# Position projections by tile inside the attention's turns of a four-layer kernel

### What is the reference?

```python
x = x + _L0_ffn_ref(_layernorm(x, axis=-1), ...)      # S, B, H = 8, 512, 256

ln1 = _layer_norm(hidden_states, ln1_weight, ln1_bias)
qkv = jnp.einsum('sbh,oh->sbo', ln1, qkv_weight)        # 16 heads of 16, 4 key/value groups
scores = jnp.einsum('bgqsd,bgtd->bgqst', qb, kb) * scale
scores = jnp.where(causal, scores, jnp.finfo(scores.dtype).min)
ao = jnp.einsum('bgqst,bgtd->bgqsd', jax.nn.softmax(scores, axis=-1), vb)
h1 = hidden_states + jnp.einsum('sbh,oh->sbo', ao, proj_weight)
x = _layer_norm(h1, ln2_weight, ln2_bias)
# router: top 2 of 8 experts, capacity 1280 each
fc2 = jnp.einsum('ecf,efh->ech', jax.nn.gelu(jnp.einsum('ech,ehf->ecf', xt, moe_w1)), moe_w2)
```

### Which lines change?

`position_qkv` is gone. Its projections go one tile at a time (34 small steps in the order of the position tiles) into turns 0 and 1 of the attention, on TensorE and ScalarE. The two layer norms that follow each other are made as one, from the statistics of the first: the second norm's mean is zero and its scale follows from the first variance. Probabilities have two buffers. The softmax leaves out the masked quarter (rows 0 to 3 with columns 4 to 7). The last norm moves from VectorE to ScalarE, which also makes the residual. VectorE makes the products of row 7 alone; those of rows 1 and 2 go to GpSimd. The loops of the attention's turns and of the experts are written out.

```diff
@@ -143,7 +143,6 @@
             k.bidx = k.sb(c2, "bidx", [P, NT, 8], U32)
             with ExitStack() as c3:
                 k.QKV = k.sb(c3, "QKV", [P, NT, QKVW])
-                position_qkv(k)
                 position_attention(k)
             w = RetentionWeights(k, c2)
             expert_w = ExpertWeights(k, c2)
...
-        k.open_stage(ctx)
-        wqkv = k.sb(ctx, "wqkv", [P, KC, QKVW])
-        lnw, lnb = k.sb(ctx, "ln1w", [P, KC]), k.sb(ctx, "ln1b", [P, KC])
...
-    own_rows_s, own_rows_v = (1, 7), (2, 7)
+    own_rows_s, own_rows_v = (S - 1,), (S - 1,)
     score_units = units([s for s in range(S) if s not in own_rows_s])
     value_units = units([s for s in range(S) if s not in own_rows_v])
     own_scores, own_values = units(own_rows_s), units(own_rows_v)
     NU = len(score_units)
-    assert NU == len(value_units) == 9 and len(own_values) == 3
+    NO = len(own_values)
+    assert NU == len(value_units) == 10 and NO == len(own_scores) == 2
+    parts = ((0, S // 2, S // 2), (S // 2, S, S))
+    NI = TS * S
+    EARLY, FIRST = 16, 20
...
-        PR = k.sb(ctx, "a_PR", [P, S, S, NH])
+        PRs = k.sb(ctx, "a_PR", [P, 2, S, S, NH])
...
-        ownV = k.sb(ctx, "ownV", [P, 3, G, D])
+        ownV = k.sb(ctx, "ownV", [P, NO, G, D])
...
-        psH = [k.ps(ctx, f"o_psH{s}", [P, D]) for s in range(2)]
+        psH = [k.ps(ctx, f"o_psH{s}", [P, QKVW]) for s in range(2)]
+        psQ = k.ps(ctx, "q_psQ", [P, QKVW])
...
-            with eng.Fori(2, TS) as i:
+            for i in range(2, TS):
...
+        def token_tile(m):
+            return m // S + m % S * TS
+
+        def q_bank(m):
+            return (psQ, psH[0], psH[1])[m % 3] if m < EARLY else psQ
+
+        def micro_steps(i, s):
+
+            if i == 0:
+                return range(FIRST) if s == 0 else ()
+            if i == 1:
+                return range(FIRST + 2 * s, min(FIRST + 2 * s + 2, NI + 2))
+            return ()
...
             v = row(t, bt)[:, :, QG * HD + HD:].unsqueeze(2)
-            p = PR[:, s, t, :].rearrange("p (g j) -> p g j", g=NKV).unsqueeze(3)
+            p = PRs[:, bt % 2, s, t, :].rearrange("p (g j) -> p g j", g=NKV).unsqueeze(3)
...
                         s, t0, t1 = score_units[m]
+                        pool.wait_ge(q_copied, i * S + s + 1)
                         pool.wait_ge(s_summed, i * NU + m + 1)
                         pass_gate(k, pool)
                         for t in range(t0, t1):
-                            ins = score_product(nc.gpsimd, prodS[:, m % 3, t - t0, :], i, s, t)
+                            ins = score_product(nc.gpsimd, prodS[:, (i * NU + m) % 3, t - t0, :], i, s, t)
...
+            pe.sem_inc(own_used, NO)
+            for _ in range(14):
+                pe.matmul(psA[0][:, 0, :], k.ident[:, :], k.ident[:, :], start=True, stop=True)
+            pe.wait_ge(q_weights, 48)
+
+            def turned_in(m):
+                if m < EARLY:
+                    pe.wait_ge(xq_by_dve, m + 1)
+                else:
+                    pe.wait_ge(xq_by_act, m - EARLY + 1)
+                if m >= 2:
+                    pe.wait_ge(qt_evac, (m - 1) * KC)
+                for c in range(KC):
+                    mm = pe.transpose(psT[m % 2][:, c, :], XQ[:, m % 4, c * P:(c + 1) * P], k.ident[:, :])
+                mm.then_inc(qt_ready, 1)
+
+            def projected_in(m):
+                pe.wait_ge(qt_evac, (m + 1) * KC)
+                if m >= EARLY:
+                    pe.wait_ge(q_copied, m)
+                elif m >= 3:
+                    pe.wait_ge(q_copied, m - 2)
+                for c in range(KC):
+                    mm = pe.matmul(q_bank(m)[:, :], XQT[:, m % 2, c, :], wqkv[:, c, :], start=(c == 0), stop=(c == KC - 1))
+                mm.then_inc(q_ready, 1)
...
             def turn(i, entering, leaving, last):
+                if i == 1:
+                    pe.wait_ge(weights, 64)
+                    pe.wait_ge(q_copied, EARLY)
                 for s in range(S + 4):
+                    for m in micro_steps(i, s):
+                        if m < NI:
+                            turned_in(m)
+                        if 1 <= m <= NI:
+                            projected_in(m - 1)
...
-            act.wait_ge(weights, 64)
+            act.wait_ge(x_var_ready, 2)
+            nc.scalar.activation(roots[:, :, :], roots[:, :, :], ACT.Sqrt).then_inc(x_root, 1)
+            nc.scalar.activation(spare[:, :], k.mhalf[:, 0:1], ACT.Exp)
+            act.wait_ge(q_weights, 48)
+
+            def normed_in(m):
+                t = token_tile(m)
+                act.wait_ge(x_scaled, 2)
+                act.wait_ge(qt_ready, m - 3)
+                nc.scalar.activation(XQ[:, m % 4, :], k.X[:, t, :], ACT.Identity, bias=shifts[:, 1, t:t + 1],
+                                     scale=roots[:, 1, t:t + 1]).then_inc(xq_by_act, 1)
+
+            def turned_in(m):
+                act.wait_ge(qt_ready, m + 1)
+                if m >= 2:
+                    act.wait_ge(q_ready, m - 1)
+                for c in range(KC):
+                    nc.scalar.activation(XQT[:, m % 2, c, :], psT[m % 2][:, c, :], ACT.Identity, bias=lnqb[:, c:c + 1],
+                                         scale=lnqw[:, c:c + 1]).then_inc(qt_evac, 1)
+
+            def copied(m):
+                act.wait_ge(q_ready, m + 1)
+                nc.scalar.copy(k.QKV[:, token_tile(m), :], q_bank(m)[:, :]).then_inc(q_copied, 1)
+
+            def residual(j, s):
+                t = j + s * TS
+                act.wait_ge(x_scaled, 2)
+                nc.scalar.activation(k.HS[:, t, :], k.X[:, t, :], ACT.Identity, bias=shifts[:, 0, t:t + 1],
+                                     scale=roots[:, 0, t:t + 1]).then_inc(hs_made, 1)
+
+            def normed(j, s):
+                act.wait_ge(scaled, j + 1)
+                act.wait_ge(t_ready, j * S + s + 1)
+                act.wait_ge(row_stored[s % 4], j * 32 + (s // 4 * 16 + 16))
+                hs = k.HS[:, bass.ds(j + s * TS, 1), :].rearrange("p a c -> p (a c)")
+                nc.scalar.activation(XN[:, s % 4, :], hs, ACT.Identity, bias=shift[:, s:s + 1],
+                                     scale=rstd[:, s:s + 1]).then_inc(xn_ready, 1)
...
                 for s in range(S + 3):
+                    if last and s < S:
+                        normed(i - 2, s)
+                    for m in micro_steps(i, s):
+                        if EARLY <= m < NI:
+                            normed_in(m)
+                        if 1 <= m <= NI:
+                            turned_in(m - 1)
+                        if m >= 2:
+                            copied(m - 2)
+                    if leaving and s < S:
+                        residual(i - 1, s)
+                    if entering and s == S - 2:
+                        for part, (s0, s1, t1) in enumerate(parts):
+                            act.wait_ge(sub_ready, i * 2 + part + 1)
+                            x = PRs[:, i % 2, s0:s1, 0:t1, :].rearrange("p s t h -> p s (t h)")
+                            nc.scalar.activation(x, x, ACT.Exp, scale=0.25).then_inc(exp_ready, 1)
...
-                    if entering and s == S - 2:
-                        act.wait_ge(sub_ready, i + 1)
-                        nc.scalar.activation(PR[:, :, :, :], PR[:, :, :, :], ACT.Exp, scale=0.25).then_inc(exp_ready, 1)
...
+            def by_t(x, part):
+
+                s0, s1, t1 = parts[part]
+                return x[:, s0:s1, 0:t1, :].rearrange("p s t h -> p s h t")
+
+            def each(part):
+                s0, s1, t1 = parts[part]
+                return mx[:, s0:s1, :], [P, s1 - s0, NH, t1]
...
             def probabilities(j, ch):
-                dve.wait_ge(exp_ready, j + 1)
-                ch.step(nc.vector.tensor_reduce(mx[:, :, :], by_t_p, AX.X, ALU.add))
+                PR = PRs[:, j % 2, :, :, :]
+                for part in range(2):
+                    dve.wait_ge(exp_ready, j * 2 + part + 1)
+                    n = ch.mark(nc.vector.tensor_reduce(each(part)[0], by_t(PR, part), AX.X, ALU.add))
+                ch.after(n)
                 ch.step(nc.vector.reciprocal(mx[:, :, :], mx[:, :, :]))
-                nc.vector.tensor_tensor(by_t_p, by_t_p, bc(mx[:, :, :].unsqueeze(3), [P, S, NH, S]),
-                                        ALU.mult).then_inc(p_ready, 1)
-                dve.wait_ge(p_ready, j + 1)
+                for part in range(2):
+                    row, shape = each(part)
+                    nc.vector.tensor_tensor(by_t(PR, part), by_t(PR, part), bc(row.unsqueeze(3), shape),
+                                            ALU.mult).then_inc(p_ready, 1)
+                dve.wait_ge(p_ready, j * 2 + 2)
...
-                ch.step(nc.vector.tensor_tensor(hs, hs, psH[s % 2][:, :], ALU.add))
+                dve.wait_ge(hs_made, j * S + s + 1)
+                ch.step(nc.vector.tensor_tensor(hs, hs, psH[s % 2][:, 0:D], ALU.add))
...
-            def normed(j, s):
```

(171 more changed lines are left out.)

36 lines of the change are left out of this document (24 added, 12 removed).

### What does the profiler show before the change?

One profiled execution on the slowest core, in us unless ns is written; L12 is line 12 of the kernel. 1 busy time (PEld: TensorE's weight loads), 2 busy tenths in 40 slices (PEclk: granted clock), 3 DMA queues, 4 the chain that ended last, 5 costly groups with the idle time before them and its releaser, 6 DMA issues. The chain is left out here.

```text
span 1862.5 us, 32649 instructions
## 1 busy us (share of the span) xinstructions
PE 1657.2 (89%) x10524; PEld 1278.8 (69%) x10524; DVE 1051.6 (56%) x2675; ACT 593.8 (32%) x1780; POOL 513.7 (28%) x644
## 2 busy tenths in 40 slices
PE   4999899999999792677869999998999998899998
PEld 3777677777777551666868888886666666555655
DVE  4555457777777777989562212223888887222221
ACT  1333255455455341122341111111444444111110
POOL 2222210000000116875243223232544552100000
PEclk9999899999999986777779999999999999899999
DMA  8666500000000000000133223322110110000000
GB/s 220 111 115 114 103 13 12 13 13 13 12 12 1 10 1 6 1 24 23 46 138 91 91 90 93 117 64 103 30 34 28 28 31 5 1 23 11 23 11 23
DMA packets 92257, 88.34 MB, mean 47 GB/s; under 512 B 11456, under 2 KB 82048, under 8 KB 91776
## 3 DMA queue, kind: packets, MB, share of 16 engines
q1 hardware_dynamic: 74368, 57.80, 13.0%
q0 software_dynamic: 6912, 18.88, 3.9%
q10 hardware_dynamic: 10880, 10.49, 1.6%
HBM read 46.64 MB, written 23.20 MB: 37 GB/s over the span
## 5 line engine op out<-in xcount | busy, mean ns | idle before, releaser
L795 ACT ACTIVATE probs<-psS,nm 128x256 f32<-128x256 f32 x256 | 119.1, 470 | 183.0 <-DVE nm L828 183.0
L1672 DVE COPY YE<-e_psY 128x512 f32<-128x512 f32 x40 | 27.7, 692 | 220.6 <-PE e_psY L1618 220.6
L1608 PE MATMUL e_psH<-e_XT,w 128*128 128x256 f32 x640 | 144.8, 379 | 0.0
L1618 PE MATMUL e_psY<-w,e_HT 128*128 128x256 f32 x640 | 144.0, 379 | 0.0
L826 DVE TENSOR_REDUCE mx<-psS 128x2 f32<-128x512 f32 x128 | 87.8, 686 | 83.6 <-PE psS L716 81.5
L716 PE MATMUL psS<-Rec,QT 128*128 128x256 f32 (+1 forms) x512 | 132.3, 381 | 0.9 <-ACT QT L783 0.9
L1618 PEld LDWEIGHTS e_psY<-w,e_HT 128*128 128x128 f32 x640 | 121.6, 190 | 16.5
L1576 POOL DMA_INDIRECT XE<-token_rows,held x80 | 76.0, 950 | 192.8 <-PE e_psX L1595 173.5
L1608 PEld LDWEIGHTS e_psH<-e_XT,w 128*128 128x128 f32 x640 | 118.8, 190 | 14.7
L442 PE MATMUL psKV<-wkv,XT 128*128 128x384 f32 (+1 forms) x384 | 121.6, 467 | 1.4 <-ACT XT L492 1.4
L1648 ACT ACTIVATE e_HT<-e_psH 128x512 f32<-128x512 f32 x80 | 47.8, 597 | 227.4 <-PE e_psH L1608 220.9
(11 more groups left out here) (264 smaller groups left out, 3610.4 us busy)
## 6 DMA issues: line engine op xcount, KB each, us to landing
KD<-KV SPq DMA_DIRECT2D x256, 66.0 KB, 2.5
expert_out<-YE ACTq DMA_DIRECT2D x40, 256.0 KB, 2.2
w<-in_w SPq DMA_DIRECT2D x16, 512.0 KB, 4.2
X<-in_x SPq DMA_DIRECT2D x8, 512.0 KB, 7.5
x_turned<-XT SPq DMA_DIRECT2D x32, 128.0 KB, 2.3
XS<-x_turned SPq DMA_DIRECT2D x8, 512.0 KB, 3.9
token_rows<-o_XN SPq DMA_DIRECT2D x32, 128.0 KB, 1.7
out_x<-X SPq DMA_DIRECT2D x8, 512.0 KB, 2.9
```

Of the source, the lines that this page charges most:

```text
L795: nc.scalar.activation(probs[:, b.q % 4, hg, :], psS[b.q % 2][:, hg, :], ACT.Exp, bias=nm[:, b.q % 2, hg:hg + 1], scale=scale, accum_out=s ...
L1608: mm = pe.matmul(psH[c % 2][half][:, m, :], w1[:, s, kc, f:f + P], XT[:, c % 2, kc, :], start=(m == 0 and kc == 0), stop=(m == 1 and kc == ...
L1618: mm = pe.matmul(psY[c % 2][:, j, :], HT[:, c % 2, m, j * P:(j + 1) * P], w2[:, s, m, :], start=(j == 0 and m == 0), stop=(j == 1 and m == ...
```

### How fast was the old version?

| | before |
|---|---|
| time, median of 3 runs | 1867.95 us (1866.56 to 1868.33) |
| time of the profiled execution | 1864.37 us |
| its span | 1862.5 us |
| TensorE busy | 1657.2 us (89%) |
| VectorE busy | 1051.6 us (56%) |
| ScalarE busy | 593.8 us (32%) |
| GpSimd busy | 513.7 us (28%) |

### Did it help?

Change in run time: -2.6%.

| | before | after |
|---|---|---|
| time, median | 1867.26 us | 1818.52 us (1814.93 to 1820.22) |
| ratio, 95% interval | | 0.9735 (0.9723 to 0.9747) |
| span of the profiled execution | 1862.5 us | 1817.3 us |
| VectorE / ScalarE / GpSimd busy | 1051.6 / 593.8 / 513.7 us | 997.8 / 641.3 / 504.5 us |

The change is faster by 2.65%, 48.7 us. Windows of the kernel after (stretch, length, busy PE, PEld, DVE, ACT, POOL, granted clock): from the first norm operation to the end of turn 0, turn 1, turn 2, turn 3, and the 20 us of the experts that answer to the first of the earlier trace rows.

A forecast was written before the change was run, and what follows sets the result against it. Projecting all 32 tiles before attention held up the start; VectorE bound the steady turns, with GpSimd to become their limit. Gains of 46 (start), 9 (two steady turns) and 6 (experts) sum to 61 us: 1807 us predicted, between 1785 and 1832.

The forecast's parts named there:

- Turn 0: Start of the position attention: only eight tiles needed to begin, so it ends about 46 us after the stage began, not 92.5.
- Turn 1: Second attention turn: the other 24 tiles go into TensorE's and ScalarE's idle time, its length of 42.65 us left as is.
- Turns 2 and 3: Steady attention turns: VectorE falls to 37 us, GpSimd rises to 41 and becomes the limit; 45 us a turn, 4.5 gained each.
- Experts: Loop ends in the experts, where TensorE idles: written out, 6 of about 7 us go.
- The rival: Mixed TensorE and ScalarE queues: 34 steps each wait 4 us at half clock, first two turns about 145 us; slower, 0.03.
- the largest term: Projections and first attention turn: 46 us off the path, by starting once eight tiles are projected.
- the last ones: Last turns of the attention, after the steady ones: forecast to stay as they are.

### Why was the prediction right in its range, and where its sum went wrong?

The main cause of the 48.7 us is the overlap at the start of the attention: scores begin when the first tiles are projected, instead of after all 32. With all 34 projection steps ahead of GpSimd's first product, and the rest of the change kept, the kernel took 1863.3 us where the change took 1818.5 and the kernel before 1867.3. In the traces the stretch from the first norm to the end of turn 0 fell from 92.5 to 39.6 us.

**Turn 0, forecast 46 us off the path: 53 us.** The mechanism was right. The copy of the first tile began 6.3 us after the first norm operation, not after 9, and VectorE came to its row 7 after 26.9 us, not after 34.

**Turn 1, forecast unchanged: 11.4 us longer.** This is the step that failed. It took ScalarE's 4.58 busy us of 42.65 for room into which 14 projection steps would fit. But a busy share does not say when an engine is free. A round of two steps and one row's value sums took 8.07 us. The steps and the value sums stood in TensorE's queue in such an order that ScalarE waited while TensorE summed values, and GpSimd and VectorE waited while the steps ran. With the value sums ahead of the steps, and nothing else changed, turn 1 fell from 54.1 to 49.6 us and the time to 1810.9 us. Without steps in it, it took 43.1 us. The remaining 6.5 us go with the number of steps: four fewer took off 3.7 us. Running all steps ahead of the first value sum was worse (57.0 us).

**Turns 2 and 3, forecast 4.5 us shorter each: 1.4 and 2.0 us** (1.4 and 0.4 from one reciprocal of VectorE to the next). The busy times were not the trouble: VectorE, forecast to fall from 44.72 us to 37, was busy 38.6 in turn 3, and GpSimd, forecast at 41, 37.8 in turn 2. What failed is the step that such a turn takes as long as its busiest engine, GpSimd, and a few microseconds. The turn's end waits for row 5's projection, which stands in TensorE's queue behind value sums that wait for GpSimd's last products: VectorE stood 3.60 us for it at the end of turn 3. At the end of turn 2 VectorE was held in a subtraction for 7.9 us while GpSimd ran its products; a pause of GpSimd that ended the hold shortened the turn by only 1.3 us, since the same wait lay behind it. Moving five products to GpSimd made its last products later, by 4.4 and 5.5 us in the two turns. With the products put back, the two turns took 44.0 and 40.5 us instead of 48.3 and 46.6 (VectorE busy 42.0 and 38.7 of them, so there it is the limit again), and the whole kernel 1810.8 us. Against the kernel before, the change without this part shortens the two turns by 5.7 and 6.5 us. The forecast counted this part as a gain; it costs 6 to 8 us (0.9702 against 0.9735 of the time before is 6.2 us of 1868, and in the traces the attention is 8.1 us shorter without it).

**Second buffer of probabilities, not in the sum: nothing.** With one buffer the turns were the same within 0.1 us, and the kernel took 1815.2 us.

**Experts, forecast 6 us: 7.8 us in the trace,** 8.4 with the loops put back alone.

**The rival,** that each of 34 steps would wait out a round trip of 4 us, did not come about in turn 0: a step there took 1.5 to 2.2 us, at a granted clock of 0.98. In turn 1 its price came about, through the cause that it named, the mixed queues: 8.07 us for a round with two steps, though at a granted clock of 0.95 and not at half.

The time lay in the range because the largest term was right to within 7 us and the range was 47 us wide; what it says of the turns after the first did not come out. The errors have opposite signs: 7 us and 2 us more than forecast in turn 0 and the experts; 11.4, 5.6 and 1.4 us less in turn 1, the steady turns and the last ones. The rest of the gap of 12 us to the forecast of 1807 lies in stages that the change does not touch, which differed by a few microseconds from one execution to the next; why they did stays open.

The lowest median, 1808.0 us (0.9683, 0.9670 to 0.9697), came from four changes together, and beats both kernels: value sums ahead of the steps in turn 1, a pause of GpSimd for VectorE's subtraction, in turns 2 and 3 a row's projection ahead of the next row's value sums, and four more steps in turn 0. The products put back on VectorE were not tried together with these.

### What carries over to other kernels?

Room on an engine that runs its instructions in order is a place in its queue, not a busy share: before moving work into a stage, write down what stands behind each moved piece and who waits for that. Before moving work off the busiest engine, look at what ends the turn; here the products given to the less busy engine were those that the end waited for. And test a new overlap by undoing the overlap alone: it told in one run that the other parts of the start gained nothing.

### What did the runs show of the hardware that was not expected?

A VectorE instruction with two SBUF inputs can be held for as long as GpSimd runs products without a gap: 7.92 us for a 128x256 subtraction, and 10.65 us for a product that takes 0.41 us at best. Gaps of 0.20 us brought the longest product down to 1.00 us. The Trainium skill says in the GPSIMD Engine Reference, section "Key points", that GpSimd shares its SBUF interfaces with VectorE, with contention for VectorE instructions with two SBUF inputs. This trace agrees: both held instructions are of that kind, and reductions with one input kept their 1.22 us. Not every run of GpSimd holds VectorE: with the five products put back on VectorE, a subtraction in two parts took 2.35 us within 25 GpSimd products. What decides it stays open.

TensorE's granted clock fell after waits of 2.3 us. The 24 value sums of row 5 in turn 2 and a window of TensorE's clock (the figure 0.52), in the change:

```profile
773.64 4.54 PE L1065 MATMUL o_psA<-ident,prodV 128*128 128x128 f32 x24 [2.33 <-POOL prodV L977]
```

```profile
776.00:778.00 2.00, 2.00 (x11) 2.00 (x11) 2.00 (x1) 0.00 (x0) 2.00 (x4) 0.52 0.00 0
```

The same sums with the five products put back on VectorE, in turn 3 (clock 1.00):

```profile
817.07 2.92 PE L1065 MATMUL o_psA<-ident,prodV 128*128 128x128 f32 x24 [0.70 <-POOL prodV L977]
```

```profile
817.00:820.00 3.00, 2.93 (x25) 2.96 (x26) 2.85 (x6) 0.84 (x2) 3.00 (x5) 1.00 0.12 44
```

In the change TensorE waited 2.33 us for products, the granted clock was then near the lower level of 1.2 GHz, and the sums took 4.54 us. With the products put back the wait was 0.70 us, the clock stayed at the upper level, and the same sums took 2.92 us. The other turn of each kernel shows the same: 4.54 us after 2.32 in turn 3 of the change, 2.92 after 0.69 in turn 2 with the products put back. In the 6 us up to 774 us, most of the wait included, TensorE was busy 2.50 us in the change; whether the wait alone lowers the clock stays open.
